# Conditional mix with a low-rank adapter: the sum of z on VectorE and ScalarE, and a float32 low rank with K = 16

### Which function is being tuned?

```python
W = weights[condition]
x = x + jnp.einsum('bct,bcd->bdt', x, W)
B_req, A_req = B[adapter_ids], A[adapter_ids]      # A: 2048 x 16, B: 16 x 2048
Bx = jnp.einsum('bni,bri->bnr', x, B_req)          # n is the channel, i the time
x = x + jnp.einsum('bnr,bor->bno', Bx, A_req)      # scaling is 1
```

### Which lines change?

The spread matmul, its constant and the split of z are gone. ScalarE copies two of the four parts of z from PSUM, VectorE adds the other two to them and adds the two pairs; VectorE writes the sum to the rows of two row tiles (twice the last addition), ScalarE copies it to the rows of the other two. The low rank is one float32 product with K = 16 in each row tile, A is turned straight from the loaded buffer, and GpSimd does nothing but pick the mixing matrices. ScalarE now copies the units of batch b+1 ahead of its share of z of b. The adapter's buffer holds A ahead of B, since the 32-wide blocks of the turn overlap by 16 and the last one reads 16 columns beyond A. The loads and stores are the same in size, number and order.

```diff
@@ -4,17 +4,13 @@
 from concourse import mybir
 
 F32 = mybir.dt.float32
-F32R = mybir.dt.float32r
 I32 = mybir.dt.int32
 ALU = mybir.AluOpType
-AX = mybir.AxisListType
 
 P = 128
 BATCHES, CHANNELS, TIME = 64, 128, 2048
 CONDITIONS = 16
 RANK = 16
-HL = 2 * RANK
-
 
 TILE = 32
 
@@ -23,9 +19,11 @@
 IN_UNIT = CHUNKS // UNITS
 UNIT = IN_UNIT * P
 BLOCK = 32
-QUADS = P // BLOCK
+
 
 JS = UNIT // BLOCK
+
+BY_DVE, BY_ACT = (0, 1), (2, 3)
 
 BANK_OF = (0, 1, 2, 0)
 BODY = 4
@@ -59,7 +57,6 @@
             return ctx.enter_context(nc.semaphore(name))
 
         ident = sbuf("ident", [P, P])
-        spread = sbuf("spread", [P, P // RANK, RANK])
         w_all = sbuf("w_all", [P, CONDITIONS, P])
         ids = sbuf("ids", [1, 2, BATCHES], I32)
         w_first = [sbuf(f"w_first{k}", [P, P]) for k in range(2)]
@@ -68,20 +65,18 @@
         x_out = [sbuf(f"x_out{k}", [P, TIME]) for k in range(BODY)]
         m_sel = [sbuf(f"m_sel{k}", [P, P]) for k in range(BODY)]
 
-        ab_in = [sbuf(f"ab_in{k}", [P, (CHUNKS + JS) * RANK]) for k in range(BODY)]
-        a_hl = [sbuf(f"a_hl{i}", [P, JS, HL], F32R) for i in range(2)]
-        at_turn = sbuf("at_turn", [P, JS, BLOCK])
-        at = [sbuf(f"at{i}", [P, JS, BLOCK], F32R) for i in range(2)]
+
+        ab_in = [sbuf(f"ab_in{k}", [P, (JS + CHUNKS) * RANK]) for k in range(BODY)]
+        at = [sbuf(f"at{i}", [P, JS, BLOCK]) for i in range(2)]
         ft = [[sbuf(f"ft{i}{u}", [P, UNIT]) for u in range(UNITS)] for i in range(BODY)]
-        z_t = sbuf("z_t", [P, P])
-        g_hi = sbuf("g_hi", [P, P], F32R)
-        g_lo = sbuf("g_lo", [P, P], F32R)
+
+        z_pair = [sbuf(f"z_pair{i}", [RANK, P]) for i in range(2)]
+        z_two = [sbuf(f"z_two{i}", [RANK, P]) for i in range(2)]
+        z_all = [sbuf(f"z_all{i}", [P, P]) for i in range(2)]
 
         f_bank = [psum(f"f_bank{i}") for i in range(max(BANK_OF) + 1)]
         low_bank = [psum(f"low_bank{u}") for u in range(UNITS)]
-        zg_bank = psum("zg_bank")
-        z_ps = zg_bank[:, 0:P]
-        g_ps = zg_bank[:, P:2 * P]
+        z_bank = psum("z_bank")
 
         ids_in = sem("ids_in")
         w_in = sem("w_in")
@@ -93,25 +88,24 @@
 
         ident_zeroed = sem("ident_zeroed")
         ident_made = sem("ident_made")
-        constants_made = sem("constants_made")
         m_picked = sem("m_picked")
-        a_rounded = sem("a_rounded")
-        a_split = sem("a_split")
         a_turned = sem("a_turned")
-        at_made = sem("at_made")
 
         f_made = sem("f_made")
         copied = sem("copied")
         z_done = sem("z_done")
-        z_joined = sem("z_joined")
-        g_done = sem("g_done")
-        g_rounded = sem("g_rounded")
-        g_split = sem("g_split")
+        z_copied = sem("z_copied")
+        z_paired = sem("z_paired")
+        z_placed_dve = sem("z_placed_dve")
+        z_placed_act = sem("z_placed_act")
         low_done = sem("low_done")
         added = sem("added")
 
-        def raw_a(k):
-            return ab_in[k][:, CHUNKS * RANK:].rearrange("p (j r) -> p j r", r=RANK)
+        def rows_of_z(c):
+            return z_bank[TILE * c:TILE * c + RANK, 0:P]
+
+        def rows_of_unit(u):
+            return slice(BLOCK * u, BLOCK * u + RANK)
 
         block = ctx.enter_context(nc.Block())
 
@@ -152,7 +146,7 @@
                     if begun(b - 1) and exists(k + BODY - 1, last):
                         adapter = adapter_of(b + BODY - 1)
                         sp.wait_ge(z_done, b)
-                        sp.wait_ge(a_split, b)
+                        sp.wait_ge(a_turned, b)
                         load_ab((k - 1) % BODY, adapter)
                     if begun(b - 2):
                         sp.wait_ge(added, UNITS * (b - 1))
@@ -182,28 +176,11 @@
                 cond = pool.value_load(ids[0:1, 0, bass.ds(b, 1)], min_val=0, max_val=CONDITIONS - 1)
                 nc.gpsimd.tensor_tensor(m_sel[k][:], w_all[:, cond, :], ident[:], ALU.add).then_inc(m_picked, 1)
 
-            def round_a(k):
-
-                nc.gpsimd.tensor_copy(a_hl[k % 2][:, :, 0:RANK], raw_a(k)).then_inc(a_rounded, 1)
-
-            def rest_of_a(k, b):
-
-                pool.wait_ge(a_rounded, b + 1)
-                nc.gpsimd.tensor_tensor(a_hl[k % 2][:, :, RANK:HL], raw_a(k), a_hl[k % 2][:, :, 0:RANK],
-                                        ALU.subtract).then_inc(a_split, 1)
-
-            def place_at(k):
-
-                nc.gpsimd.tensor_copy(at[k % 2][:], at_turn[:]).then_inc(at_made, 1)
-
             pool.wait_ge(ids_in, 32)
             pool.wait_ge(ident_made, 1)
             for k in range(2):
                 pool.wait_ge(w_first_in[k], 16)
                 nc.gpsimd.tensor_tensor(m_sel[k][:], w_first[k][:], ident[:], ALU.add).then_inc(m_picked, 1)
-            pool.wait_ge(ab_loaded[0], 16)
-            round_a(0)
-            rest_of_a(0, 0)
             pool.wait_ge(w_in, 16)
             pick_m(2, 2)
 
@@ -213,23 +190,7 @@
                     if exists(k + 3, last):
                         if live(b):
                             pool.wait_ge(f_made, UNITS * b)
-                    if exists(k + 1, last):
-                        if live(b):
-                            pool.wait_ge(a_turned, b)
-                        pool.wait_ge(ab_loaded[(k + 1) % BODY], 16 * (q + (k + 1) // BODY + 1))
-                    if exists(k + 3, last):
                         pick_m((k + 3) % BODY, b + 3)
-                    if exists(k + 1, last):
-                        round_a((k + 1) % BODY)
-                        pool.wait_ge(a_turned, b + 1)
-                        if live(b - 1):
-                            pool.wait_ge(low_done, b - 1)
-                        rest_of_a((k + 1) % BODY, b + 1)
-                        place_at(k)
-                if last:
-                    pool.wait_ge(a_turned, BATCHES)
-                    pool.wait_ge(low_done, BATCHES - 2)
-                    place_at(BODY - 1)
 
             turn(0, False)
             with pool.Fori(1, TURNS - 1) as q:
@@ -243,17 +204,41 @@
                 act.wait_ge(f_made, UNITS * b + u + 1)
                 nc.scalar.copy(ft[k][u][:], f_bank[BANK_OF[u]][:]).then_inc(copied, 1)
 
+            def copy_z(b):
+
+                act.wait_ge(z_done, b + 1)
+                if live(b):
+                    act.wait_ge(z_paired, 2 * b)
+                for i in range(2):
+                    nc.scalar.copy(z_two[i][:], rows_of_z(2 * i)).then_inc(z_copied, 1)
+
+            def place_z(k, b):
+
+                act.wait_ge(z_placed_dve, len(BY_DVE) * b + 1)
+                if live(b - 1):
+                    act.wait_ge(low_done, b - 1)
+                for u in BY_ACT:
+                    nc.scalar.copy(z_all[k % 2][rows_of_unit(u), :], z_all[k % 2][rows_of_unit(BY_DVE[0]), :]
+                                   ).then_inc(z_placed_act, 1)
+
+            for u in range(UNITS):
+                copy_unit(0, u, 0)
+
             def turn(q, last):
                 for k in range(BODY):
                     b = BODY * q + k
-                    if live(q):
-                        act.wait_ge(added, UNITS * (b - BODY + 1))
-                    for u in range(UNITS):
-                        copy_unit(k, u, b)
+                    if exists(k + 1, last):
+                        if live(b - BODY + 2):
+                            act.wait_ge(added, UNITS * (b - BODY + 2))
+                        for u in range(UNITS):
+                            copy_unit((k + 1) % BODY, u, b + 1)
+                    copy_z(b)
+                    place_z(k, b)
 
             turn(0, False)
-            with act.Fori(1, TURNS) as q:
+            with act.Fori(1, TURNS - 1) as q:
                 turn(q, False)
+            turn(TURNS - 1, True)
 
         @block.vector
         def _(dve):
@@ -270,41 +255,39 @@
                 for u in range(UNITS):
                     add_unit(k, u)
 
-            def turn_a(k, b):
-
-                dve.wait_ge(a_split, b + 1)
-                if live(b):
-                    dve.wait_ge(at_made, b)
-                nc.vector.transpose(at_turn[:], a_hl[k % 2][:].bitcast(F32)).then_inc(a_turned, 1)
-
-            def join_z(b):
-
-                dve.wait_ge(z_done, b + 1)
-                nc.vector.tensor_copy(z_t[:], z_ps).then_inc(z_joined, 1)
-
-            def split_g(b):
-
-                dve.wait_ge(g_done, b + 1)
-                nc.vector.tensor_copy(g_hi[:], g_ps).then_inc(g_rounded, 1)
-                dve.wait_ge(g_rounded, b + 1)
-                nc.vector.tensor_tensor(g_lo[:], g_ps, g_hi[:], ALU.subtract).then_inc(g_split, 1)
-
-            nc.vector.memset(z_ps, 0.0).then_inc(constants_made, 1)
-            dve.wait_ge(ident_made, 1)
-            first_halves = ident[:].rearrange("k (m t r) -> k t r m", t=TILE // RANK, r=RANK)[:, 0:1]
-            nc.vector.tensor_reduce(spread[:], first_halves.to_broadcast([P, P // RANK, RANK, P // TILE]),
```

(73 more changed lines are left out.)

### What does the profiler show before the change?

One profiled execution on the slowest core, in us unless ns is written; L12 is line 12 of the kernel. 1 busy time (PEld: TensorE's weight loads), 2 busy tenths in 40 slices (PEclk: granted clock), 3 DMA queues, 4 the chain that ended last, 5 costly groups with the idle time before them and its releaser, 6 DMA issues.

```text
span 412.1 us, 16202 instructions
## 1 busy us (share of the span) xinstructions
PE 391.6 (95%) x6272; PEld 364.7 (88%) x6272; DVE 249.7 (61%) x514; ACT 151.6 (37%) x257; POOL 134.0 (33%) x263
## 2 busy tenths in 40 slices
PE   2899999999999999999999999999999999999971
PEld 2899999999999999999999999999999999999951
DVE  1046567567656656755765675576567567656654
ACT  1443343344334334333433433443343343334310
POOL 1433432432342343244234324323423432342210
PEclk9999999999999999999999999999999999999985
DMA  6999999999999999999999999999999999998456
GB/s 232 371 413 374 390 385 386 391 398 382 399 390 394 383 396 397 384 392 390 386 390 391 399 377 398 394 390 389 394 391 382 391 402 383 392 398 322 162 205 204
DMA packets 29776, 152.36 MB, mean 370 GB/s; under 512 B 3268, under 2 KB 3524, under 8 KB 13764
## 3 DMA queue, kind: packets, MB, share of 16 engines
q1 hardware_dynamic: 29764, 152.19, 95.5%
HBM read 85.07 MB, written 67.11 MB: 369 GB/s over the span
## 4 chain that ended last, share of the span: by engine, by line
PE 95%; DVE 2%; DMA 1%; SPq 1%; issue 0%; DVEq 0%; ACT 0%; POOL 0%; POOLq 0%
PE f_bank L331 56%; PE low_bank L368 17%; PE zg_bank L345 16%; PE zg_bank L354 6%; DVE x_out L262 2%; DMA w_first<-in_L_cond_weights 1%; SPq L133 0%; SPq L136 0%; ACT ft L244 0%; DVEq L51 0%; POOL m_sel L203 0%; DVE g_hi L288 0%; SPq L129 0%; DVE g_lo L290 0%; DVE z_t L283 0%
## 5 line engine op out<-in xcount | busy, mean ns | idle before, releaser
L331 PE MATMUL f_bank<-m_sel,x_in 128*128 128x128 f32 x2048 | 241.9, 277 | 8.9 <-POOL m_sel L203 8.0
L331 PEld LDWEIGHTS f_bank<-m_sel,x_in 128*128 128x128 f32 x2048 | 236.2, 194 | 9.2 <-issue 9.2
L244 ACT COPY ft<-f_bank 128x512 f32<-128x512 f32 x256 | 150.3, 587 | 240.9 <-PE f_bank L331 235.3
L262 DVE TENSOR_TENSOR x_out<-low_bank,ft 128x512 f32<-128x512 f32 x256 | 158.8, 682 | 53.4 <-PE low_bank L368 53.4
L192 POOL TENSOR_TENSOR a_hl<-ab_in,a_hl 128x256 fp32r<-128x256 f32 x64 | 46.9, 733 | 226.8 <-DVE at_turn L278 226.6
L283 DVE COPY z_t<-zg_bank 128x128 f32<-128x128 f32 x64 | 18.7, 292 | 89.9 <-PE zg_bank L345 89.9
L345 PE MATMUL zg_bank<-ft,ab_in 128*16 128x128 f32 x2048 | 68.5, 274 | 2.9 <-DVE g_lo L290 2.9
L345 PEld LDWEIGHTS zg_bank<-ft,ab_in 128*16 128x16 f32 x2048 | 50.3, 96 | 10.6 <-issue 3.0
L278 DVE STREAM_TRANSPOSE at_turn<-a_hl 128x512 f32<-128x512 f32 x64 | 44.8, 700 | 11.4 <-POOL a_hl L192 11.4
L368 PEld LDWEIGHTS low_bank<-g_hi,at 32*128 32x128 f32 x1024 | 34.5, 189 | 16.0 <-issue 15.4
L368 PE MATMUL low_bank<-g_hi,at 32*128 32x128 f32 x1024 | 43.7, 288 | 2.2 <-DVE g_hi L288 2.2
(11 more groups left out here) (9 smaller groups left out, 2.1 us busy)
## 6 DMA issues: line engine op xcount, KB each, us to landing
x_in<-in_x SPq DMA_DIRECT2D x63, 1024.0 KB, 8.7
out<-x_out SPq DMA_DIRECT2D x62, 1024.0 KB, 7.1
ab_in<-in_lora SPq DMA_DIRECT2D x64, 256.0 KB, 7.5
out<-x_out SPq DMA_DIRECT2D x8, 256.0 KB, 2.8
x_in<-in_x SPq DMA_DIRECT2D x4, 256.0 KB, 3.9
w_first<-in_L_cond_weights SPq DMA_DIRECT2D x2, 64.0 KB, 4.2
ids<-in_itok_B SPq DMA_DIRECT2D x2, 0.2 KB
w_all<-in_L_cond_weights SPq DMA_DIRECT2D x1, 0.5 KB, 7.9
```

The lines of the kernel that those rows point to most:

```text
L244: nc.scalar.copy(ft[k][u][:], f_bank[BANK_OF[u]][:]).then_inc(copied, 1)
L262: nc.vector.tensor_tensor(x_out[k][:, UNIT * u:UNIT * (u + 1)], low_bank[u][:], ft[k][u][:], ALU.add).then_inc(added, 1)
L331: last = nc.tensor.matmul(f_bank[BANK_OF[u]][:, P * c:P * (c + 1)], x_in[k][:, UNIT * u + P * c:UNIT * u + P * (c + 1)], m_sel[k][:], star ...
```

### How long did it take before?

| | before |
|---|---|
| median of 3 runs | 413.74 us (413.62 to 413.98) |
| the profiled execution: its time, its span | 414.18 us, 412.1 us |
| PE busy | 391.6 us, 95% |
| PEld busy | 364.7 us, 88% |
| DVE busy | 249.7 us, 61% |
| ACT busy | 151.6 us, 37% |
| POOL busy | 134.0 us, 33% |
| packets of the DMA queue, share of 16 engines' span | 95.5% |
| bytes moved, mean rate | 152.36 MB, 370 GB/s |
| chain that ended last | PE 95%, DVE 2%, DMA 1% |

### What was predicted before the run?

TensorE and the DMA engines were both taken to bound the middle, TensorE alone from about 375 us. 375 + 19 us of transfers = 394, plus 3 us to finish: span near 397 us, time 399 us, range 393 to 408 us.

### Faster or slower?

Change in run time: -3.0%.

The changed kernel takes 401.62 us (median of 4 runs, 401.51 to 401.69), the kernel before, measured beside it, 413.86 us. The ratio is 0.9703, with a 95% interval of 0.9691 to 0.9715: faster by 12.2 us. It lies inside the forecast range of 393 to 408 us and 2.6 us above the forecast of 399 us.

What follows compares the result with a forecast made beforehand.

Steps and rivals of the forecast that it cites:

- the middle: Loop up to about 375 us: DMA engines full at 392 GB/s, so the turn keeps its rate despite TensorE's saving.
- the tail: After about 375 us, loads over: about 7.5 MB moved in 19 us instead of 37 us, then 3 us to finish.
- what TensorE saves in a turn: TensorE's sequence in each turn: 0.37 us less, 24 us over 64 turns, which would end near 390 us.
- The spread was priced at 0.33 us: Spread matmul on TensorE in each turn: its removal saves 207.85 - 207.52 = 0.33 us.
- The low rank was priced like z: Low rank on TensorE in each turn: 32 float32 instructions take 1.00 us, as z does, instead of 1.04 us.
- the supposed DMA limit: DMA engines in the middle: 392 GB/s at share 1.01, 2.38 MB a turn in 6.07 us, taking most of the 24 us.
- The row tiles with K = 16 in float32: Low rank: side by side expected; strongest way to slower if not, 3.66 us, about 560 us; slower overall had 0.08.
- the sum of z fits the slack: VectorE and ScalarE, busy 65 and 40 us of 100: four and four small operations a turn fit, within the 3.7 us mix.

### Why the time came out in the range and the prediction's steps did not

**The main cause.** The kernel became 12.2 us faster, 413.86 to 401.62 us, because the spread matmul is gone from a TensorE sequence that has no gaps. Left out alone, with the kernel otherwise as before, it brought 414.27 us down to 400.95 us, 13.3 us; put back into the changed kernel, it brought that up to 415.97 us. Each turn on TensorE went from 6.03 to 5.87 us, which over 64 turns is 10 us, and the drain became 1.6 us shorter.

**The step that failed: the middle was taken for bound by the DMA engines.** The prediction read a DMA share of 1.01 at 392 GB/s as a limit, let the middle keep its turn of 6.03 us, and put the whole gain into the tail: what is moved in the last 37 us was to take 19 us at that rate, and 3 us more to finish. It is the other way round. With the change the DMA engines moved 402 GB/s in the middle at the same share of 1.01. With half of the store bytes left out of the changed kernel the turn stayed at 5.87 us, at 312 GB/s, and the kernel took 400.29 us. A limit came in sight only with half of the changed kernel's low-rank matmuls left out: TensorE waited for x 28 times, all after 180 us, and a turn took 5.73 us there, 2.36 MB a batch at 412 GB/s. When half of the stores' bytes went as well, TensorE waited for x only in the first 21 us and the time fell from 383.97 to 372.76 us. So both kernels ran above the limited turn of 5.73 us: by 0.30 us before, and by 0.14 us after. The Trainium skill (Perfetto Trace Analysis, Identifying the Most-Contended Engine) says that 16 DMA engines make occupancy misleading, and to use HBM utilization instead: the trace agrees, with one share of 1.01 at two rates, 392 and 402 GB/s.

The rows before held the sign. In the kernel before TensorE had no wait for x in its whole list of waits. SyncE, which issues the loads, waited 49.3 us for the mix to free x buffers (us in total, times, longest):

```profile
SPq L124 <- PE f_bank L331: 49.3, 59, 3.9
```

A load of x was issued as soon as its buffer was free and landed in 8.7 us, with some 20 us until its mix, four turns on. Transfers that were the bound would have kept TensorE waiting, and their landing times would have grown to fill those turns: with half of the low rank's matmuls left out they grew from 10.6 us (loads issued from 60 to 90 us) to 18.6 us (from 210 us on), and the waits for x began when they got there. SyncE's own wait is a weaker sign than TensorE's: it waited for the mix 6.4 us in the changed kernel, and 6.3 us where the transfers did hold TensorE back.

**The size that failed: what TensorE saves in a turn, forecast 0.37 us, measured 0.16 us.** Two terms make the miss. The spread was priced at 0.33 us, from its first matmul to the mix's first matmul; it costs 0.22 us, from first weight load to first weight load, and taking it out alone gave 13.3 / 64 = 0.21 us. The rest of the 0.33 us is a gap of 0.11 us between the mix's first weight load and its first matmul. The gap is gone in the changed kernel and in the kernel before without its spread, yet from the mix's first weight load to the next first weight load of z it is 3.77 us with and without it, so the gap cost nothing. The low rank was priced like z, 1.00 us for 32 float32 instructions, a gain of 0.04 us; it takes 1.10 us, a loss of 0.06 us against the 1.04 us of the split one. With the spread in both kernels the changed one is the slower by 1.7 us (415.97 against 414.27 us). Why 32 instructions take 1.10 us in row tiles and 1.00 us in z's column tiles was not tested; the rows show only that the low rank's weights have 128 columns and z's 16, and that their loads are busy for 0.98 and 0.79 us.

**Two errors that cancelled.** A full 0.37 us a turn on TensorE would have ended near 390 us, and the supposed DMA limit took 9 us of that back, which gave 399 us. In truth TensorE saved less than half of it and nothing took it back. That the time fell inside the range, 2.6 us from the forecast, was luck: two wrong terms nearly offset each other.

**The tail.** Forecast was a gain of some 15 us there. Read from the two timelines, the last mix begins at 388.85 us before and at 378.12 us after, and the spans end at 412.1 and 399.8 us: 23.3 and 21.7 us. So the last mix comes 10.7 us earlier, and the drain is 1.6 us shorter. In the kernel before, the last z waits behind four additions of VectorE for the split of the spread's result; after, the last z starts as soon as the z and the low rank ahead of it are through. Before, then after:

```profile
397.90 1.30 PE L345 MATMUL zg_bank<-ft,ab_in 128*16 128x128 f32 x32 [2.86 <-DVE g_lo L290]
...
404.06 1.12 PE L368 MATMUL low_bank<-g_hi,at 32*128 32x128 f32 x16 [2.23 <-DVE g_hi L288]
```

```profile
384.06 1.07 PE L328 MATMUL z_bank<-ft,ab_in 128*16 128x128 f32 x32
...
387.20 1.17 PE L344 MATMUL low_bank<-z_all,at 16*128 16x128 f32 x32 [2.07 <-DVE x_out L247]
...
391.60 2.09 PE L344 MATMUL low_bank<-z_all,at 16*128 16x128 f32 x32 [3.22 <-DVE x_out L247]
```

The last z starts 5.9 us after the last mix, in place of 9.1 us before, but half of these 3.1 us is lost again, since the last two low ranks wait 2.07 and 3.22 us for VectorE's additions. The drain is a chain of low rank, additions, low rank, additions, store, and bytes have little part in it: the DMA share was 0.51 from 391 to 401 us before and 0.48 from 380 to 390 us after, and halving what the changed kernel stores made the whole of it only about 1.3 us faster.

**What held.** The row tiles with K = 16 in float32 do run side by side: the low rank takes 1.10 us, not the 3.7 us that the mix takes for as many instructions. And the sum of z fits the slack of the other two engines: VectorE went from 61% to 68% busy, ScalarE from 37% to 55%, the sum is placed about 3.8 us before TensorE reads it, and TensorE has no wait for it.

### What carries over to other kernels?

Whether transfers bound a stretch is read from who waits: if the consumer never waits for a load, and the loads' time from issue to landing stays level and short of the time until they are needed, there is room, whatever the busy share says. A rate is a limit only once a faster consumer stops raising it, and buffers can hide the limit for long: with half of the low rank left out it took over 180 us before TensorE first waited, so the limited turn is read behind that point, not from the kernel's mean. The price of one instruction in a gapless TensorE sequence is the distance between first weight loads, before and behind it, not between first matmuls. When an estimate rests on two limits that nearly coincide, remove work from each alone before trusting their sum: here 0.2 us a turn on TensorE was worth its full 13 us, and a fifth of the bytes next to nothing.

### What did the hardware show that was not expected?

One core's 16 DMA engines sustained 424 GB/s of mixed loads and stores in transfers of 1 MB, in two stretches of 100 us; the share was 0.91 at 312 GB/s, 1.01 at 392 and 402, and 1.02 at 424. The time from issue to landing told the states apart better: 5.9 us for an x load at 312 GB/s (from 150 to 300 us), 8.7 at 392, 9.2 at 402, and at 424 it grew from 10.6 to 18.6 us. There the 16 semaphore updates by which each transfer tells of its landing drew apart, from 2.9 to 12.1 us between first and last, and whole batches came at only 412 GB/s. The Trainium skill (DMA: Bandwidth & Descriptors, Specifications) gives a fabric ceiling of 435 GB/s for the 16 engines; the 424 GB/s measured lies 2.5% under it. TensorE's granted clock was 1.00 through the middle in every run, the one with 28 short waits for x, of 0.5 us at most, too.
